# A first batch in halves, with its start and its evictions in another order

**Profile.** One profiled execution on the slowest core, in us unless ns is written; L12 is line 12 of the kernel. 1 busy time (PEld: TensorE's weight loads), 2 busy tenths in 40 slices (PEclk: granted clock), 3 DMA queues, 4 the chain that ended last, 5 costly groups with the idle time before them and its releaser, 6 DMA issues.

```text
span 453.5 us, 7367 instructions
## 1 busy us (share of the span) xinstructions
PE 418.5 (92%) x2580; PEld 255.9 (56%) x2580; DVE 297.3 (66%) x692; ACT 204.6 (45%) x336; POOL 95.6 (21%) x120
## 2 busy tenths in 40 slices
PE   3885898296999999999999999999999999999997
PEld 1753786184644584457545664467445844574445
DVE  4597756548587868776786868685878675745122
ACT  1296318512386127913592248532771269114210
POOL 4758130124002500232022300250025001000000
PEclk9986999797999999999999999999999999999999
DMA  6604131041033304132323122510312040001001
GB/s 200 207 1 124 63 94 48 2 139 48 1 140 74 113 24 140 47 93 69 93 93 93 46 62 100 124 62 24 139 12 81 23 126 15 1 21 74 0 1 46
DMA packets 29219, 32.44 MB, mean 72 GB/s; under 512 B 10120, under 2 KB 24592, under 8 KB 29200
## 3 DMA queue, kind: packets, MB, share of 16 engines
q1 hardware_dynamic: 28608, 32.19, 23.2%
q10 hardware_dynamic: 592, 0.01, 0.1%
HBM read 23.73 MB, written 4.27 MB: 62 GB/s over the span
## 4 chain that ended last, share of the span: by engine, by line
PE 85%; DVE 9%; ACT 2%; issue 1%; DMA 1%; ACTq 0%; DVEq 0%
PE fbank L1465 53%; PE fbank L1489 11%; PE fbank L1398 5%; PE mbank L1438 5%; PE mbank L1333 4%; PE mbank L1449 2%; PE fbank L1421 1%; DMA small_rows<-L_attn_bv_dram 1%; DVE r L1021 1%; DVE xn L983 1%; PE fbank L1355 1%; DVE sum_xy L899 1%; PE fbank L1518 1%; DVE square L890 1%; PE mbank L1367 1%
## 5 line engine op out<-in xcount | busy, mean ns | idle before, releaser
L1465 PE MATMUL fbank<-r,w 128*128 128x512 f16 x896 | 196.5, 379 | 0.0
L1465 PEld LDWEIGHTS fbank<-r,w 128*128 128x128 f16 x896 | 87.7, 98 | 103.1
L670 ACT ACTIVATE r<-fbank 128x512 f16<-128x512 f32 x112 | 66.0, 595 | 138.4 <-PE fbank L1465 138.4
L1040 DVE SCALAR_TENSOR_TENSOR r<-fbank,r 128x512 f16<-128x512 f32 x112 | 76.6, 689 | 56.3 <-ACT r L670 56.3
L1489 PE MATMUL fbank<-w,r 128*128 128x256 f16 x448 | 51.8, 273 | 0.0
L473 POOL TENSOR_TENSOR dist<-dist,causal 128x128 f32<-128x128 f32 x28 | 12.1, 463 | 185.4 <-ACT dist L642 185.4
L1465 PE MATMUL fbank<-h_t,w 128*128 128x512 f16 x224 | 49.5, 379 | 0.0
L1489 PEld LDWEIGHTS fbank<-w,r 128*128 128x128 f16 x448 | 43.7, 98 | 5.4 <-DVE r L1040 0.2
L1398 PE MATMUL fbank<-r,w 128*128 128x256 f16 x256 | 31.4, 280 | 9.6 <-DVE r L1021 9.5
L636 ACT ACTIVATE square<-coords_wide,pos_neg 128x128 f32<-128x128 f32 (+3 forms) x56 | 36.5, 726 | 1.7 <-DMA coords_wide<-coords_dram 1.7
L1465 PEld LDWEIGHTS fbank<-h_t,w 128*128 128x128 f16 x224 | 21.9, 98 | 25.0
(11 more groups left out here) (149 smaller groups left out, 479.1 us busy)
## 6 DMA issues: line engine op xcount, KB each, us to landing
coords_wide<-coords_dram SPq DMA_DIRECT2D x7, 768.0 KB, 4.6
x_keep<-L_attn_x_dram SPq DMA_DIRECT2D x8, 512.0 KB, 5.6
x_cur<-x_new SPq DMA_DIRECT2D x8, 512.0 KB, 2.9
out_dram<-y SPq DMA_DIRECT2D x15, 256.0 KB, 2.2
x_in<-L_attn_x_dram SPq DMA_DIRECT2D x7, 512.0 KB, 3.4
x_t<-L_attn_x_turned_dram SPq DMA_DIRECT2D x7, 512.0 KB, 3.3
norm_wide<-norms_dram SPq DMA_DIRECT2D x7, 512.0 KB, 4.6
k_bits<-L_ffn_k_dram SPq DMA_DIRECT2D x3, 512.0 KB, 9.3
```

The source lines that it names most:

```text
L670: nc.scalar.activation(r[:, 0, use % NF, :], fbank[use % FBANKS][:, :], ACT.Relu)\
L1040: nc.vector.scalar_tensor_tensor(out=r[:, 1, use % NF, :], in0=fbank[use % FBANKS][:, :], scalar=0.0, in1=r[:, 0, use % NF, :], op0=ALU.ma ...
L1465: last = nc.tensor.matmul(fbank[use % FBANKS][:, :], weights[:, k, m * P:(m + 1) * P], source[:, part, k, :], start=(k == 0 and part == 0) ...
```

**Starting point.**

| | before |
|---|---|
| median of 3 runs | 456.51 us (455.86 to 457.82) |
| profiled execution | 455.27 us, span 453.5 us |
| TensorE busy | 418.5 us (92%) |
| VectorE, ScalarE, GpSimd busy | 297.3, 204.6, 95.6 us |
| mean granted TensorE clock | 0.969 of full speed |

**Task.**

```python
xn = layernorm(x)
V = xn @ wv.T + bv                          # 16 heads share one attention matrix
pos = xn @ w3d.T + b3d                      # 3 coordinates per token
scores = -distance(pos, pos) / hd ** 0.5    # causal
x = x + (softmax(scores) @ V) @ wo.T + bo
h = concat([layernorm(x), -layernorm(x)])   # 512
h = relu(s0 * (h @ sign(k0))) * 2           # 1024
h = relu(s1 * (h @ sign(k1))) * 2           # 1024
x = x + s2 * (h @ sign(k2))                 # 256
```

**Patch.** Everything lies in what runs once, ahead of the loop over batches. The two halves of x get their statistics apart. The power of two that scales wvo comes from the product of the largest entries of wo and wv (times D), not from the largest entry of the finished product. Copies of bv go from VectorE to ScalarE, as do the second half's z squares. Of the eight tiles of w1, GpSimd converted five and ScalarE three; now it is GpSimd four, ScalarE two and VectorE two. The rest is order: loads, spreads, values, transposes and evictions.

```diff
 # SyncE and ScalarE: loads
             sp.dma_start(x_in[:, 0:NT // 2, :], ...).then_inc(half_loaded, 16)
-            sp.dma_start(x_in[:, NT // 2:, :], ...).then_inc(x_loaded, 16)
             sp.dma_start(wo_rows[:, :, :], ...).then_inc(wo_loaded, 16)
             sp.dma_start(wv_rows[:, :, :], ...).then_inc(wv_loaded, 16)
+            sp.dma_start(x_in[:, NT // 2:, :], ...).then_inc(x_loaded, 16)
             sp.dma_start(k0_bits[:, :, :], ...).then_inc(k0_loaded, 16)
+            sp.dma_start(bo_wide[:, :], spread(bo)).then_inc(rows_loaded, 16)
+            load_keep(0)
             for half in range(2):
                 ...                                     # k1
-            sp.dma_start(bo_wide[:, :], spread(bo)).then_inc(rows_loaded, 16)
             load_x(1)
-            load_keep(0)
...
+            act.dma_start(small_rows[COORDS * ND:, :], bv...).then_inc(bv_loaded, 16)
+            act.dma_start(b3d_wide[:, :], spread(b3d)).then_inc(rows_loaded, 16)
             for j, s in enumerate((s0, s1, s2)):
                 act.dma_start(scales[:, j:j + 1], spread(s)).then_inc(scales_loaded, 16)
-            act.dma_start(small_rows[COORDS * ND:, :], bv...).then_inc(bv_loaded, 16)
-            act.dma_start(b3d_wide[:, :], spread(b3d)).then_inc(rows_loaded, 16)
 # GpSimd
-            rstd1_of(0)
-            normalize1_late()
+            rstd1_of_half(0)
...
+            rstd1_of_half(1)
+            normalize1_late()
...
+            w0_scaled_tile(0)
             w0_tile(0)
-            w0_tile(1)
             first_mask(0)
-            w1_tile(0)
-            w1_tile(1)
             first_bias(0)
+            w0_scaled_tile(1)
             rstd1_of(1)
+            w0_tile(1)
+            rstd2_of_half(0)
             w1_tile(2)
-            rstd2_of_half(0)
             w1_tile(3)
             first_mask(1)
             w1_tile(4)
+            w1_tile(5)
+            center(1)
             first_bias(1)
             ...                                         # w2
-            center(1)
             rstd2_of_half(1)
 # ScalarE
             first_xn1_hi(0)
-            first_xn1_hi(1)
+            ...                                         # bv_wide
             first_squares(0)
             ...                                         # wvo, high part
+            first_xn1_hi(1)
...
             first_squares(1)
+            w1_tile(0)
+            w1_tile(1)
             v_hi(0, 2, late_v_banks)
             v_hi(0, 3, late_v_banks)
-            w1_tile(NF - 3)
-            w1_tile(NF - 2)
+            first_h_hi(0)
             first_distance(1)
-            first_h_hi(0)
+            for use in range(PAIRS):
+                first_relu_hi(0, use)
             first_exponent(1)
             first_probs_high(1)
-            w1_tile(NF - 1)
-            for use in range(PAIRS + 1):
-                first_relu_hi(0, use)
+            first_relu_hi(0, PAIRS)
...
+            first_h_hi(1)
             squares(1, 3)
             squares(1, 2)
-            first_h_hi(1)
-            squares(1, 1)
-            squares(1, 0)
             first_relu_hi(1, 0)
             first_relu_hi(1, 1)
+            squares(1, 1)
             first_relu_hi(1, 2)
+            first_relu_hi(1, 3)
+            squares(1, 0)
             distance(1, 0)
             distance(1, 1)
             exponent(1, 0)
             exponent(1, 1)
             probs_high(1)
-            first_relu_hi(1, 3)
-            for use in range(PAIRS, 2 * PAIRS):
+            for use in range(PAIRS, 2 * PAIRS - 1):
                 first_relu_hi(1, use)
             xn1_hi(2)
-            h_hi(1)
+            first_relu_hi(1, 2 * PAIRS - 1)
             ...                                         # v_hi(2, t)
+            h_hi(1)
 # VectorE
-            ln1_stats(0, range(HT, NT))
-            ln1_var(0)
+            first_ln1_var(0)
...
+            ln1_stats(0, range(HT, NT))
+            first_ln1_var(1)
+            first_xn1_lo(0)
+            for j, (rows, loaded) in enumerate(((wo_rows, wo_loaded), (wv_rows, wv_loaded))):
+                dve.wait_ge(loaded, 16)
+                nc.vector.tensor_reduce(largest[:, j:j + 1], rows[...], AX_X, ALU.max,
+                                        apply_absolute_value=True).then_inc(largest_found, 1)
+            first_positions(0)
...
-            first_xn1_lo(0)
-            for c in range(ND):
-                dve.wait_ge(wvo_summed, c + 1)
-                nc.vector.tensor_reduce(largest_of_tile[:, c:c + 1], fbank[1 + c][:, 0:D], AX_X, ALU.max, ...)
-            nc.vector.reduce_max(largest[:, 0:1], largest_of_tile[:, :], AX_X).then_inc(largest_found, 1)
-            first_positions(0)
-            first_xn1_lo(1)
             powers_of(0)
-            first_z_squares(0)
+            first_z_squares()
             take_factors(0)
-            first_sums(0)
+            first_sum_xy(0)
+            first_sum_xyz(0)
             ...                                         # wvo, low part
-            ...                                         # bv_wide
+            ...                                         # v_bias
+            first_xn1_lo(1)
+            ln1_stats(1)
             first_positions(1)
-            first_z_squares(1)
             first_probs_low(0)
             v_lo(0, 0)
             v_lo(0, 1)
-            ...                                         # v_bias
-            ln1_stats(1)
             ln1_var(1)
             ...                                         # softmax_factor, residual, ln2_stats
             first_ln2_var(0)
-            first_sums(1)
+            first_sum_xy(1)
             first_normalize2(0)
+            first_sum_xyz(1)
+            first_h_lo(0)
             v_lo(0, 2, late_v_banks)
             v_lo(0, 3, late_v_banks)
-            first_h_lo(0)
+            w1_tile(6)
+            w1_tile(7)
...
-            first_relu_lo(0, 0)
-            first_probs_low(1)
-            for use in range(1, PAIRS):
+            for use in range(PAIRS):
                 first_relu_lo(0, use)
             normalize1_t(1)
+            first_probs_low(1)
...
-            first_finish(0)
             first_h_lo(1)
             z_squares(1)
-            for use in range(3):
+            first_finish(0)
+            for use in range(PAIRS):
                 first_relu_lo(1, use)
             sums(1, 0)
             sums(1, 1)
-            first_relu_lo(1, 3)
...
-            h_lo(1)
             ...                                         # v_lo(2, t), positions_of(2, t), negate_pos(2)
+            h_lo(1)
 # TensorE
             wvo_tile(0)
-            pe.wait_ge(xn1_late_done, HT)
-            first_turn_xn1(1)
             wvo_tile(1)
             sum_positions(fbank[0], range(HT))
-            spread_coords(0)
+            spread_coords(0, [2])
             turn_largest()
-            sum_positions(fbank[0], range(HT, NT))
-            spread_coords(1)
+            spread_coords(0, [0, 1])
+            first_turn_xn1(1)
             spread_powers(0)
-            for t in range(HT):
-                values(0, t, D, late_v_banks)
             ...                                         # bv_wide by wo_t
-            for t in range(HT, NT):
-                values(0, t, D, late_v_banks)
+            values(0, 0, D)
+            values(0, 1, D)
+            sum_positions(fbank[0], range(HT, NT))
+            spread_coords(1, [0, 1])
             for qt in range(HT):
                 first_attend(qt)
-            keep_warm(fbank[0], 12)
+            spread_coords(1, [2])
+            for t in range(HT, NT):
+                values(0, t, D, late_v_banks)
+            keep_warm(fbank[0], 8)
             first_turn_xn2(0)
...
             first_layer1(0, 7)
+            first_turn_xn2(1)
             first_layer2(0, 0)
-            first_turn_xn2(1)
             first_layer2(0, 1)
...
-            for m in range(4):
+            for m in range(5):
                 first_layer1(1, m)
             attend(1, 0)
             attend(1, 1)
-            first_layer1(1, 4)
+            first_layer1(1, 5)
             attend(1, 2)
             attend(1, 3)
-            for m in range(5, NF):
-                first_layer1(1, m)
-            turn_xn2(1)
+            first_layer1(1, 6)
+            first_layer1(1, 7)
+            values(2, 0)
+            values(2, 1)
             first_layer2(1, 0)
-            for t in range(NT):
-                values(2, t)
+            values(2, 2)
+            values(2, 3)
+            turn_xn2(1)
             first_layer2(1, 1)
```

More of the change, by code:

```diff
@@ L428, in rstd1_of, with rstd1_of_half @@
             def rstd1_of(i):
-                pool.wait_ge(ve1_done, i * 1 + 1)
+                pool.wait_ge(ve1_done, i * 1 + 2)
                 nc.gpsimd.tensor_tensor(norm1[:, :, 1], ve1[:, :], neg_half[:, :], ALU.pow).then_inc(rstd1_done, 1)
+            def rstd1_of_half(half):
+                pool.wait_ge(ve1_done, half + 1)
+                at = slice(HT * half, HT * half + HT)
```

(113 more changed lines are left out.)

78 lines of the change are left out of this document (37 added, 41 removed).

**Outcome.** Faster: a run takes 3.0% less time than it did.

| | before | changed |
|---|---|---|
| median | 456.6 us (455.86 to 457.82, 4 runs) | 442.86 us (442.64 to 443.01, 4 runs) |
| ratio | | 0.9696, 95% interval 0.9674 to 0.9718 |
| profiled execution, span | 455.27 us, 453.5 us | 442.64 us, 440.8 us |
| TensorE busy | 418.5 us (92%) | 416.8 us (95%) |
| VectorE, ScalarE, GpSimd busy | 297.3, 204.6, 95.6 us | 301.8, 205.3, 95.7 us |

What follows compares the result with a forecast made beforehand. TensorE was taken to bound the steady batches, and before about 112 us to wait on VectorE and ScalarE chains. Gains of 6, 7 and 3 us sum to 16: 456.5 - 16 = 440.5, predicted 441 us, range 434 to 450.

Steps and rivals of the forecast that it cites:

- third stretch: Last stretch, up to batch 2: values of batch 2 and half an output cover batch 1's 3.7 us turn wait; gain 3 us.
- the head of batch 0: Start of batch 0: its values start 4 us earlier, its first layer 6 us earlier; gain 6 us.
- its second half: Batch 0's second half: 6 us of the 8.4 us eviction wait and the 1.3 us h_t wait go; gain 7 us.
- The forecast way to end slower: VectorE's batch 1 statistic waits for late x; first half loses 10 us, ending at 460 us; slower: 0.04.
- its reasons: Head of batch 0: scale without product wv*wo and broadcast earlier, first-half statistics, earlier bv load; first layer 6 us earlier.
- TensorE's granted clock would stay low between 24 and 49 us: Head of batch 0: TensorE's clock stays low from 24 to 49 us, since the waits only move.
- the filling with second-half values: Head of batch 0: values of the second half fill part of TensorE's 4.5 us wait for xn2.
- 1.3 us for h_t: Batch 0's second half: the 1.3 us h_t wait goes, as the turn moves ahead of the second layer's outputs.
- The next limit: Batch 0's second half: batch 1's attention limits next, one tile later than before, so 6 of 8.4 us are kept.

**Why the prediction was right in its time, and wrong in its third stretch.**

441 us were forecast, in a range of 434 to 450 us, and 442.9 us measured: 13.7 us gained, not 15.5. The total is that near in part by luck: three terms of 6, 7 and 3 us were summed, for the head of batch 0, its second half, and the stretch from there to batch 2. By the trace the gain was 4.5 us up to the first layer, 9.9 us from there to the end of the second half's second layer, and -1.7 us from there to batch 2. A term too small made up for part of one with the wrong sign. The forecast way to end slower did not occur: VectorE began the statistics of batch 1 at 22.13 us without a wait for x.

**Main cause.** In batch 0's second half the fourth pair of first-layer tiles was evicted behind the distances, roots and exponentials of batch 1, and TensorE waited 8.4 us for it. The kernel of before, then the changed one:

```profile
85.74 1.34 ACT L657 ACTIVATE probs_hi<-probs 128x768 f16<-128x768 f32 x2
86.99 0.57 ACT L625 ACTIVATE r<-fbank 128x512 f16<-128x512 f32 x1
87.60 0.69 DVE L1021 SCALAR_TENSOR_TENSOR r<-fbank,r 128x512 f16<-128x512 f32 x1 [5.10 <-ACT r L625]
88.34 7.12 PE L1398 MATMUL fbank<-r,w 128*128 128x256 f16 x52 [8.37 <-DVE r L1021]
...
71.87 1.07 ACT L636 ACTIVATE r<-fbank 128x512 f16<-128x512 f32 x2
...
73.23 8.20 PE L1435 MATMUL fbank<-r,w 128*128 128x256 f16 x72 [0.69 <-DVE r L1055]
```

Moving that eviction ahead of them, in the kernel of before and with nothing else changed, gave 7.6 us by the medians (449.0 against 456.6 us) and 5.9 us by the spans of the profiled executions; the fifth tile of the second layer ahead of batch 1's attention made it 9.4 us (447.1 us), by the spans 8.7 us. With all orders from the turn (the transposes) of the second half on put back, the changed kernel took 452.7 us, 9.8 us more. So some 9 of the 13.7 us lie in this place.

**The head of batch 0: the values of batch 0 4 us earlier, the first layer and the time 6 us.** The values came 3.9 us earlier by the trace, as forecast, but no sum stood behind the 4 us, and they met it with a cost that nobody had counted (below); the first layer came 4.5 us earlier and not 6, and with the first half's changes alone the kernel gained 3.7 us. The term was too large by about 2 us. Of its reasons one held well: the place of the scale's broadcast. With it put back behind the second half's positions and coordinates the values started 1.9 us later and the kernel took 447.1 us, 4.2 us more; a part of that comes from the other steps that moved with it, as in that kernel TensorE also waited 3.2 us for the values' low parts. The load of bv was a wait of its own in the kernel of before:

```profile
PE fbank L1530 <- DMA small_rows<-L_attn_bv_dram: 4.6, 1, 4.6
```

That wait is gone, and the first transposes start 4.5 us earlier (6.67 against 11.16 us). With the load late again they started at 9.90 us, so it carries 3.2 us of this, but the values came only 1.2 us later and the kernel lost 0.9 us. In the changed kernel VectorE's positions then started at 13.54 us after 0.98 us of waiting for the broadcast of bo, issued sixth in its queue and 10.2 us under way. Taking the scale from the maxima of wo and wv was not run alone; the last maximum ended at 12.6 us and the product wv*wo at 12.3 us, so in this order it hardly came sooner. The statistics by halves and the two w1 tiles on VectorE were not run alone either.

The sum missed a new cost. The broadcast of the scale came 6.9 us earlier (15.85 against 22.70 us), the values only 3.9 us. Between them VectorE's sum of squares (two inputs in SBUF) met GpSimd's float16 subtraction of w0 and took 2.40 us instead of 0.56 us, the low parts of the scaled weights queued behind it: 1.84 us. In the kernel of before no GpSimd instruction ran beside it:

```profile
23.20 0.56 DVE L899 SCALAR_TENSOR_TENSOR sum_xy<-square 128x384 f32<-128x384 f32 x1
```

With the broadcast late and the subtraction past, it took 0.55 us. What the kernel would gain with the subtraction alone moved out of the way was not run. The Trainium skill, "SBUF — State Buffer", section "SBUF: two separate sides", says that VectorE and GpSimd share a pair of ports that one of them holds for a whole instruction while the other is blocked, and that a VectorE operation with two SBUF inputs needs it against a GpSimd operation that reads SBUF. The trace agrees: the subtraction ran from 17.12 to 19.42 us, and the sum of squares ended at 19.83 us.

That TensorE's granted clock would stay low between 24 and 49 us, as the waits only move, held for the first part alone. It was 0.71 of full speed from 24 to 40 us (0.78 before), and 0.95 from 40 to 49 us, where it had been 0.63: TensorE now comes through that stretch sooner, with the wait for xn2 2.2 us instead of 4.5 us, in part by the filling with second-half values that was forecast (1.5 us of products at 28.74 us).

**The second half: 6 of the 8.4 us, and 1.3 us for h_t.** Right in mechanism and too small. By the trace the stretch from the second half's first layer to the end of its second layer gained 7.9 us, and the wait for h_t, 1.3 us ahead of it before, was gone. The next limit was the attention's probabilities, as forecast, but it cost just 1.3 us with the fifth tile ahead, and 3.0 us without. The forecast also left out the clock: behind the 8.4 us wait TensorE was granted 0.50 of full speed, the lower of its two levels, from 88.34 to 90.20 us, and 1.00 at that place with the eviction moved.

**The last stretch: 3 us gained, as values of batch 2 cover the 3.7 us wait for the normalized x of batch 1's turn. This step failed.** The stretch lost 1.7 us. Values of batch 2 need the normalized x of batch 2, and the change put that normalization on VectorE ahead of the last two residuals of batch 1. It waited 2.46 us for an x that waits for norms on their way through memory, ran 1.1 us longer beside GpSimd, and held up the residuals and all behind them. TensorE then stood for 5.6 us, longer than the 3.7 us it was to save. It came out of the wait slow, but so had the kernel of before; sixteen products of the last layer, before and changed, and sixteen of the changed kernel some six microseconds later:

```profile
112.91 2.88 PE L1421 MATMUL fbank<-w,r 128*128 128x256 f16 x16
...
99.70 3.23 PE L1458 MATMUL fbank<-w,r 128*128 128x256 f16 x16
...
106.29 1.91 PE L1458 MATMUL fbank<-w,r 128*128 128x256 f16 x16
```

So the loss lies more in the waiting than in the clock. The prediction read what covers the wait, and not what the cover waits for. With the normalization behind the residuals the kernel took 440.1 us, 2.7 us less, and with the whole stretch in the order of before 440.8 us, 2.1 us less. With the normalization behind the residuals TensorE still waited 3.7 us for batch 2's low parts, as long as the wait that was to be covered: that kernel is only 0.6 us faster than the one with the order of before, not 3 us.

**Why a part put back does not cost what it brought.** The same eviction order put back in the changed kernel cost only 3.4 us, although its 8.4 us wait returned whole. The new wait of 5.6 us shrank to 2.8 us, and the 1.3 us for the probabilities vanished. 8.4 less the 0.7 us that stood there, less 2.8 and 1.3, is 3.6 us. This is the loss of the last stretch again: part of what the eviction won was waited away there. The parts that were run do not add up to the whole: 3.7 us for the first half and 9.4 us for eviction and tile, less the 2.1 us lost in the last stretch, are 11.0 of the 13.7 us. The other 2.7 us are open. Among what was not run alone is the earlier turn of the second half, whose 1.3 us wait was still there with eviction and tile alone; and the runs of one kernel spread by 0.4 to 3.2 us.

**What to carry to other kernels.**

Where an in-order engine serves two chains, look for the short step that the bottleneck waits for behind a long chain that nobody needs yet: moving one eviction was worth 7.6 us of 456.6. Before filling a wait with other work, follow that work's own inputs to their end, over DMA as well, on every engine's queue; if they come no sooner than what was waited for, the wait only changes its name. Value a part by adding it to the old kernel as well as by taking it from the new one: here the two gave 7.6 and 3.4 us.

**What the runs showed of the hardware.**

- A VectorE instruction with two SBUF inputs beside a GpSimd float16 subtraction took 2.40 us, alone 0.55 to 0.56 us. A residual step with an input in PSUM took its usual 0.48 us (29.53 us) wholly beside the next such subtraction (28.40 to 30.52 us).
- The same with float32 on GpSimd: beside its centering of x, a VectorE instruction of 128x512 took 1.76 us instead of 0.68 us, and in the kernel with the normalization late one of only 128x4 took 1.25 us instead of 0.16 us. Such a delay shows as a longer instruction, not as a wait.
- Norms of 4 KB on their way through DRAM and back, spread to 128 partitions, took 4.2 us from the store's issue to the load's and 4.2 us from there to their first use: 8.4 us.
- In the changed kernel TensorE was granted 1.00 of full speed up to the 5.6 us stop, 0.50 from 97.15 to 99.50 us behind it, 0.56 to 102.77 us and 1.00 from there. Behind the 3.7 us stop of the kernel before it was 0.50 from 109.69 to 112.90 us and 0.63 to 115.60 us.
